# Six of 71 expert tiles are moved into the rope of the last rear iteration, in PSUM banks that the rope has already read

## The diff under test

Six expert tiles (GAP) are computed whole within the last rear iteration, after its projections and before the first scores. Their rows and the first four weight blocks are loaded by DMA from DRAM ahead of the rope, the other two within it; the weights of the other tiles are still copied on VectorE from SBUF. Their products stand in the five banks whose rope readers (`turn_a2_0` to `turn_a4_0`) come first, the bias of the down product is added by a fifth matmul against the identity, and VectorE adds the weighted results between the masks of the first and of the second scores. TensorE waits for these results ahead of `attend(0)`. GpSimd writes them back after `project1(0)`. The run of tiles has 65 instead of 71, and the plan covers 40 tiles instead of 36.

```diff
--- before.py
+++ after.py
@@ -109,9 +109,10 @@
 NTILE = (TOPK * NT + NE * (P - 1)) // P
 ROW = C + 2
 XG = 12
-AHEAD = 36
+GAP = 6
+AHEAD = 40
 LATER = max(AHEAD, NTILE - AHEAD)
-assert AHEAD % XG == 0 and 8 + 2 * NE <= AHEAD - XG and P * AHEAD + NE * (P - 1) <= TOPK * B * P * (T // P - 2)
+assert 6 + 2 * NE <= AHEAD - GAP - XG and P * AHEAD + NE * (P - 1) <= TOPK * B * P * (T // P - 2)
 
 
 def program(nc, a, out):
@@ -342,6 +343,14 @@
         s_experts = sem("s_experts")
         s_pad = sem("s_pad")
         s_tab, s_plan = sem("s_tab"), sem("s_plan")
+        near = carve(hid_both[:, 2048:4096], 2048)
+        gx, gh = near([P, GAP, ROW]), near([P, 2, 512])
+        gxT = gated[:, 1, :].rearrange("p (k c) -> p k c", k=4)
+        s_grows = sem("s_grows")
+        s_gw = [sem(f"s_gw{j}") for j in range(GAP)]
+        s_gt, s_gxt, s_gup = sem("s_gt"), sem("s_gxt"), sem("s_gup")
+        s_ggelu, s_gdown, s_gy = sem("s_ggelu"), sem("s_gdown"), sem("s_gy")
+        s_gback = sem("s_gback")
         s_xg = [sem(f"s_xg{k}") for k in range(XG)]
         s_w1 = sem("s_w1")
         s_tp, s_xt = sem("s_tp"), sem("s_xt")
@@ -775,9 +784,15 @@
                 tp.free(k, f"res3_{pr}")
 
             tp.skip_bank()
+            if tp.tiles:
+                tp.tiles.gap(tp)
             scores1(0)
             turn_k()
+            if tp.tiles:
+                tp.tiles.gap_results()
             scores1(1)
+            if tp.tiles and tp.me == "pe":
+                tp.eng.wait_ge(s_gy, GAP)
             attend(0)
             scores1(2)
             scale_v(2)
@@ -793,6 +808,7 @@
                 tp.where[new] = tp.where[old]
             project1(0)
             if tp.tiles:
+                tp.tiles.gap_back()
                 tp.tiles.begin(tp)
             tp.part = "pre"
             tp.do("dve", "inverse", ["sum_in"], lambda: nc.vector.reciprocal(sum_c, sum_c))
@@ -974,6 +990,11 @@
                 e.wait_ge(s_line["pe"], (NITER - 2) * dry.count["pe"] + dry.where["hid2_3"][1])
                 e.dma_start(w_dn, a["w_dn"].rearrange("e p m c -> p e (m c)")).then_inc(s_experts, 16)
             tiles = Tiles(e, me)
+            if me == "sp":
+                tiles.gap_rows()
+                e.wait_ge(s_line["pe"], (NITER - 2) * dry.count["pe"] + dry.where["down0"][1])
+                for j in range(4):
+                    tiles.gap_weights(j)
             run(NITER - 1, {"rear"}, tiles)
             experts(e, me, tiles)
 
@@ -997,17 +1018,17 @@
                     return table[0:1, LATER * row + j - AHEAD:LATER * row + j - AHEAD + 1]
 
                 def expert_of(j):
-                    return e.value_load(at(j, 0), min_val=0, max_val=NE - 1)
+                    return e.value_load(at(GAP + j, 0), min_val=0, max_val=NE - 1)
 
                 def wait(s, v):
                     if v > 0:
                         e.wait_ge(s, v)
 
                 def load(J, k):
-                    if XG * J + k == AHEAD:
+                    if GAP + XG * J + k == AHEAD:
                         e.wait_ge(s_line["scat"], 16 * TOPK * B * (NITER - 2))
                         e.wait_ge(s_pad, 16 * 2 * NE)
-                    r = e.value_load(at(XG * J + k, 1), min_val=0, max_val=NE * REGION + NE * P - P)
+                    r = e.value_load(at(GAP + XG * J + k, 1), min_val=0, max_val=NE * REGION + NE * P - P)
                     wait(s_back[k], 16 * J)
                     e.dma_start(x_g[:, k, :], rows[bass.ds(r, P), :]).then_inc(s_xg[k], 16)
 
@@ -1045,9 +1066,9 @@
 
                 def take_x(J, k):
                     j = XG * J + k
-                    early = j < AHEAD
-                    if j == AHEAD:
-                        e.wait_ge(s_xt, AHEAD)
+                    early = j < AHEAD - GAP
+                    if j == AHEAD - GAP:
+                        e.wait_ge(s_xt, AHEAD - GAP)
                     e.wait_ge(s_tp, j + 1)
                     wait(s_up, j - 3)
                     (nc.scalar.copy if early else nc.vector.tensor_copy)(
@@ -1084,6 +1105,126 @@
                          "dve": [(take_x, 3), (take_w, 3), (take_y, 0)], "pool": [(back, 0)]}[me]
                 return chain, dict(load=load, turn=turn, up=up, down=down, gelu=gelu, take_x=take_x, take_w=take_w,
                                    take_y=take_y, back=back)
+
+            def gap_expert(self, j):
+                return self.e.value_load(plan[0:1, j:j + 1], min_val=0, max_val=NE - 1)
+
+            def gap_rows(self):
+
+                e = self.e
+                e.wait_ge(s_plan, STEPS_PLAN)
+                e.wait_ge(s_line["scat"], 16 * TOPK * B * (NITER - 4))
+                for j in range(GAP):
+                    r = e.value_load(plan[0:1, AHEAD + j:AHEAD + j + 1], min_val=0, max_val=NE * REGION + NE * P - P)
+                    e.dma_start(gx[:, j, :], rows[bass.ds(r, P), :]).then_inc(s_grows, 16)
+
+            def gap_weights(self, j):
+
+                e = self.e
+                x = self.gap_expert(j)
+                if j > 3:
+                    e.wait_ge(s_gup, j - 3)
+                e.dma_start(w_now[:, j % 4, :], a["w_in"][bass.ds(x, 1)].rearrange("e p m -> p (e m)"))\
+                    .then_inc(s_gw[j], 16)
+
+            def gap(self, tp):
+
+                e, me = self.e, self.me
+                n = len(tp.held)
+                turns, up0, up1, down0, down1 = (banks[:, (n + i) % 8, :] for i in (3, 4, 5, 6, 7))
+                turns = turns.rearrange("p (k t) -> p k t", k=4)
+                ups = (up0, up1)
+
+                def turn(lo, hi):
+                    if lo == 0:
+                        e.wait_ge(s_grows, 16 * GAP)
+                        tp.wait("turn_a2_0")
+                    else:
+                        e.wait_ge(s_gxt, lo)
+                    for j in range(lo, hi):
+                        ins = nc.tensor.transpose(turns[:, j % 4, :], gx[:, j, 0:C], ident[:, :])
+                    ins.then_inc(s_gt, hi - lo)
+
+                def up(j):
+                    if j < 2:
+                        tp.wait(("turn_a2_1", "turn_a3_0")[j])
+                    else:
+                        e.wait_ge(s_ggelu, j - 1)
+                    e.wait_ge(s_gxt, j + 1)
+                    e.wait_ge(s_gw[j], 16)
+                    for m in range(4):
+                        ins = nc.tensor.matmul(ups[j % 2][:, m * P:(m + 1) * P], w_now[:, j % 4, m * P:(m + 1) * P],
+                                               gxT[:, j % 4, :], start=True, stop=True, skip_group_check=True)
+                    ins.then_inc(s_gup, 1)
+
+                def down(j):
+                    if j == 0:
+                        e.wait_ge(s_experts, 48)
+                    if j in (0, 4):
+                        tp.wait("turn_a3_1" if j == 0 else "turn_a4_0")
+                    x = self.gap_expert(j)
+                    e.wait_ge(s_ggelu, j + 1)
+                    mms([(self.gap_down(j), gh[:, j % 2, m * P:(m + 1) * P],
+                          w_dn[:, bass.ds(x, 1), m * P:(m + 1) * P].rearrange("p o m -> p (o m)")) for m in range(4)]
+                        + [(self.gap_down(j), ident[:, :],
+                            w_in[:, bass.ds(x, 1), 512:512 + C].rearrange("p o m -> p (o m)"))]).then_inc(s_gdown, 1)
+
+                def take_x(lo, hi):
+                    e.wait_ge(s_gt, hi)
+                    if lo >= 4:
+                        e.wait_ge(s_gup, hi - 4)
+                    nc.scalar.copy(gxT[:, 0:hi - lo, :], turns[:, 0:hi - lo, :]).then_inc(s_gxt, hi - lo)
+
+                def gelu(j):
+                    x = self.gap_expert(j)
+                    e.wait_ge(s_gup, j + 1)
+                    if j >= 2:
+                        e.wait_ge(s_gdown, j - 1)
+                    for m in range(4):
+                        ins = nc.scalar.activation(gh[:, j % 2, m * P:(m + 1) * P], ups[j % 2][:, m * P:(m + 1) * P],
+                                                   ACT.Gelu, bias=b_in[:, bass.ds(x, 1), m], scale=2.0)
+                    ins.then_inc(s_ggelu, 1)
+                self.downs = (down0, down1)
+                if me in ("pe", "act"):
+                    e.wait_ge(s_plan, STEPS_PLAN)
+                if me == "sp":
+                    for j in range(4, GAP):
+                        self.gap_weights(j)
+                if me == "pe":
+                    turn(0, 4)
+                    up(0)
+                    for j in range(GAP):
+                        if j + 1 < GAP:
+                            up(j + 1)
+                        if j == 0:
+                            turn(4, GAP)
+                        down(j)
+                if me == "act":
+                    take_x(0, 4)
+                    for j in range(GAP):
+                        gelu(j)
+                        if j == 1:
+                            take_x(4, GAP)
+
+            def gap_down(self, j):
+                return self.downs[j // 4][:, P * (j % 4):P * (j % 4) + P]
+
```

(33 more changed lines are left out.)

## What the kernel has to compute

```python
q = _apply_rope(q, cos, sin)          # x * cos + concat([-x2, x1]) * sin
k = _apply_rope(k, cos, sin)
...
gate_logits = jnp.einsum('bpd,de->bpe', x, W_gate)
top_w, top_idx = jax.lax.top_k(gate_logits, K)          # K = 2 of E = 8
top_w = jax.nn.softmax(top_w, axis=-1)
combine = jnp.einsum('bpke,bpk->bpe', jax.nn.one_hot(top_idx, E, dtype=x.dtype), top_w)
for e in range(E):
    h = jax.nn.gelu(jnp.einsum('bpd,dm->bpm', x, W_in[e]) + b_in[e], approximate=False)
    y = jnp.einsum('bpm,md->bpd', h, W_out[e]) + b_out[e]
    out = out + combine[..., e, None] * y
x = _layernorm(x + out)
```

## Baseline

| what | value |
|---|---|
| time, median of 3 (lowest to highest) | 1356.87 us (1351.4 to 1357.7) |
| the profiled execution, its own time | 1355.54 us |
| its span in the trace | 1353.6 us |
| mean granted TensorE clock | 0.969 of full |
| PE busy | 1227.6 us (91%) |
| DVE busy | 934.2 us (69%) |
| ACT busy | 647.2 us (48%) |
| POOL busy | 475.7 us (35%) |

### Its profile

How to read it: one execution, slowest core, us unless ns; L and a number is a source line. 1 busy time by engine, 2 the same in 40 slices (tenths; PEclk the granted TensorE clock), 3 DMA queues, 4 the chain that set the end, 5 groups by cost and what they waited for, 6 DMA issues and landing times. The chain is left out here.

```text
span 1353.6 us, 44683 instructions
## 1 busy us (share of the span) xinstructions
PE 1227.6 (91%) x16735; PEld 752.5 (56%) x16735; DVE 934.2 (69%) x1967; ACT 647.2 (48%) x1330; POOL 475.7 (35%) x516
## 2 busy tenths in 40 slices
PE   6799999999999987999999999999999995799990
PEld 4345444544444542356566564756656463699990
DVE  6788887788887762266685858667585846675664
ACT  3366766666766675242432324242332422166664
POOL 7412111212111221024361625444261625466454
PEclk8899999999999997999999999999999998899995
DMA  6461122221122212330211304030130305123225
GB/s 202 133 214 50 49 53 58 54 56 50 48 53 58 54 25 52 113 92 2 81 41 31 91 15 107 0 108 15 43 85 0 94 2 162 24 61 98 71 61 192
DMA packets 80834, 94.74 MB, mean 70 GB/s; under 512 B 15744, under 2 KB 62848, under 8 KB 80560
## 3 DMA queue, kind: packets, MB, share of 16 engines
q1 hardware_dynamic: 74052, 78.49, 21.2%
q0 software_dynamic: 5472, 12.07, 2.9%
q10 hardware_dynamic: 1164, 2.11, 0.4%
HBM read 49.76 MB, written 22.56 MB: 53 GB/s over the span
## 5 line engine op out<-in xcount | busy, mean ns | idle before, releaser
L1721 DVE TENSOR_REDUCE arena<-banks 128x4 f32<-128x512 f32 (+3 forms) x336 | 343.2, 1066 | 81.7 <-PE banks L1483 77.4
L1655 ACT ACTIVATE arena<-banks 128x512 f32<-128x512 f32 x576 | 304.8, 603 | 152.2 <-PE banks L1483 147.2
L1483 PE MATMUL banks<-arena 99*32 99x512 bf16 (+7 forms) x6144 | 336.5, 330 | 21.4 <-ACT arena L1655 11.1
L1483 PEld LDWEIGHTS banks<-arena 96*32 96x32 bf16 (+1 forms) x6144 | 151.3, 97 | 185.8 <-ACT arena L1655 68.5
L480 PE MATMUL banks<-arena,h 128*128 128x512 f32 x512 | 226.7, 593 | 2.4 <-DVEq L406 1.0
L1856 POOL TENSOR_SCALAR_AFFINE_SELECT arena<-arena 128x512 f32<-128x512 f32 x128 | 79.8, 636 | 369.0 <-ACT arena L1655 367.4
L1550 PE MATMUL banks<-arena 128*32 128x512 f32 (+3 forms) x1536 | 154.0, 490 | 11.1 <-POOL arena L1856 10.9
L480 PEld LDWEIGHTS banks<-arena,h 128*128 128x128 f32 x512 | 94.7, 190 | 110.0 <-issue 105.0
L645 ACT ACTIVATE arena<-banks,sh 128x512 f32<-128x512 f32 x64 | 44.0, 687 | 218.3 <-PE banks L480 218.3
L684 POOL TENSOR_TENSOR arena<-arena,qdec 128x512 f32<-128x512 f32 x64 | 87.7, 1394 | 69.0 <-DVE arena L588 48.1
L1042 ACT ACTIVATE arena<-banks,b_in 128x128 f32<-128x128 f32 x284 | 81.3, 369 | 50.9 <-PE banks L1024 50.1
(11 more groups left out here) (191 smaller groups left out, 1745.3 us busy)
## 6 DMA issues: line engine op xcount, KB each, us to landing
arena<-arena SPq DMA_DIRECT2D x160, 128.0 KB, 2.8
arena<-k_parts SPq DMA_DIRECT2D x96, 96.0 KB
arena<-rows SPq DMA_DIRECT2D x71, 65.0 KB, 1.9
arena<-q_parts SPq DMA_DIRECT2D x64, 64.0 KB
k_parts<-arena SPq DMA_DIRECT2D x24, 128.0 KB, 3.6
q_parts<-arena POOLq DMA_DIRECT2D x24, 128.0 KB, 3.1
arena<-q_parts SPq DMA_DIRECT2D x32, 96.0 KB
arena<-in_xT SPq DMA_DIRECT2D x8, 256.0 KB, 5.3
```

The source lines that it names most:

```text
L1483: ins = nc.tensor.matmul(dst[c:c + 32, :], lhs[:, c:c + 32], rhs, start=start, stop=stop, skip_group_check=True)
L1655: nc.scalar.activation(pe_[:, s % NSLOT, :], score[s % NBANK], ACT.Exp, scale=SCALE0)\
L1721: nc.vector.tensor_reduce(mx[:, 1 if k0 else 0, qt, hs[0]:hs[-1] + 1], src, AX.X, ALU.max)\
```

## Measured

Run time went down by 0.85%.

| | before | changed |
|---|---|---|
| median (lowest to highest), us | 1357.05 (1351.4 to 1357.7) | 1344.06 (1341.14 to 1347.05) |
| ratio, 95% interval | | 0.9915 (0.989 to 0.9941) |
| span of the profiled run, us | 1353.6 | 1345.3 |
| mean granted TensorE clock | 0.969 | 0.975 |

The change makes the kernel faster by 0.85%, by the interval 0.6% to 1.1%.

What follows compares the result with a forecast made beforehand. TensorE was taken to bound the run of tiles, VectorE the last iteration's rope ahead of it. The sum was 1356.87 - 11.4 + 1.0 = 1346.5 us, with 1342 to 1352.5 in 8 of 10 cases.

Steps and rivals of the forecast that it cites:

- One tile in the run costs 1.90 us, so six give 11.4: In the run of tiles, bounded by TensorE: taking out six tiles of 1.90 us takes 11.4 us off the path.
- The hole holds the six tiles, with about 1.0 us over: In TensorE's 14.0 us idle time during the last rope: the six tiles end at about 1156.1, some 1.0 us late.
- TensorE kept working stays at full clock and gets about 1 us back: At the scores, before 1.99 us at half clock: the clock should stay full and give about 1 us back.
- VectorE's six results hold up the attention, 0.6 to 1 us lost in all: Ahead of attend(0): six results, 2.2 us together, move its start from 1160.48 to about 1161.1; 0.6 to 1 us lost.
- the 1.0 us that the sum took for lost: Up to attend(0): the loss of 0.6 to 1 us, entered in the sum as + 1.0 us.
- The strongest way to the other side: In the hole: half clock adds some 10 us, weight loads delay rope tables and swaps 2 us; about 1359 us; slower 0.06.
- The write-backs fall where GpSimd is free: On GpSimd: the write-backs of the moved tiles fall where it is free; no size given.

## Review

### Why the prediction was right

The forecast was 10.4 us less, 1346.5 us, within 1342 to 1352.5; measured were 1344.06 us, 13.0 us less by the medians, 0.9915 of before (0.989 to 0.9941).

The main cause is that six expert tiles were taken off a stretch where TensorE bounds the kernel and put into 14.0 us in which it waited for VectorE's rope. Two numbers show it. Between the start of the first attention product and the end of the last expert product the trace has 148.4 us instead of 159.7, 11.3 us less for six tiles of 1.90 us. And with the same six tiles held back until the rope had ended, all else equal, the kernel took 1362.2 us, 18 us more than with them in the hole and slower than before the change.

Point by point:

- **One tile in the run costs 1.90 us, so six give 11.4.** Right: 11.28 us by the trace. With three tiles in the rope instead of six, 5.75 us of it came back.
- **The hole holds the six tiles, with about 1.0 us over.** Right: the scores started 0.90 us after the rope's end (1158.36 against 1157.46), and the first down product came 3.8 us after the last projection where 4.3 were estimated. That us was not lost in the end: with none of the six tiles computed, the attention started 5.03 us after the rope's end, with them 5.04 us.
- **TensorE kept working stays at full clock and gets about 1 us back.** Right: the granted clock was 1.00 at 1147 us, where it had been 0.50, and the first scores took 1.07 us for 1.99. By the Trainium skill ("TensorE: Matmul & The Clock Gate", section "Loop structure matters more than you think") products that follow each other closely keep the clock up while VectorE works beside them, and a long wait between them drops it to half; the traces agree, 0.50 with the hole empty and 1.00 with it filled. What was not seen is what a half-filled hole does: with three tiles, TensorE was idle for 5.0 us behind them, the clock fell, and the attention started 5.95 us after the rope's end, with six tiles 5.04 us.
- **VectorE's six results hold up the attention, 0.6 to 1 us lost in all.** Right in mechanism, too high in size: TensorE waited 1.0 us for them, but they took 1.56 us, not 2.2, and the attention started 0.41 us later, counted from the first projection. Even that is not theirs. In the changed kernel's trace TensorE's clock came back to full 1.6 us later during the projections, which therefore ended 0.8 us later; counted from the end of the projections the attention started after 19.0 us, where it had been 19.3 us before the change. So the 1.0 us that the sum took for lost is, as far as these traces show, not lost to the moved tiles at all.
- **The strongest way to the other side: the clock falls in the thin start, and the weight loads hold up the rope's tables and swaps by 2 us.** The first half did not happen. The second did, and more than as put: the first rope product started 5.90 instead of 2.79 us after the first projection, as it waited for the sine table, queued behind six row loads and four weight blocks. But it cost nothing that can be seen. With the tables issued ahead of those loads the time was the same (1344.15 us), and from the end of the projections to the attention it took 19.0 us either way. VectorE's first rope products have gaps between them when they start early, and run without gaps when they start late.
- **The write-backs fall where GpSimd is free.** The trace agrees: they begin at 1174.64 us behind GpSimd's last scaling, and end 6.05 us before its next work, at 1188.00.

The forecast is 2.4 us above the measured median. The traces give 10.9 us up to the last product, close to the 10.4, but in part by luck: the 1.0 us of loss was not there, and 0.41 us of another origin, the clock during the projections, stood in its place. The two traces' whole spans differ by 8.3 us, as the changed kernel's was its slowest execution; where the rest of the medians' 13.0 us lies can't be seen in them, and the interval is 8.0 to 14.9 us.

### What to carry to other kernels

Where one stage is bounded by TensorE and an earlier one leaves it idle, whole units of the bounded stage can be moved into the idle time, and each is worth its full period (here 1.90 us) as long as the hole holds them; size the batch by start-up plus period against the hole, and look at which engine's results the next product waits for. Fill the hole to its end if there is work for it: an idle rest of 5.0 us let the clock fall just as an empty hole of 14 us did, and the products behind it ran at half. Before a difference of under a us between two traces is put down to the change, look at when the clock came back to full in each: here it moved the end of the projections, and the rest of the stage with it, by up to 1.6 us. Loads put ahead of a stage queue before that stage's own small tables; look at what the first instruction there waits for, and at whether the engine has gaps further down that take the delay up.

### What the runs showed of the hardware

- How soon the clock falls behind TensorE's last product differs from trace to trace (estimates from the mean of the us in which it fell). With the hole empty from 1141.14 us it read 0.61 in the 1146th us, so it fell 5.1 us after the last product; with none of the tiles computed it fell 4.6 us after it, with three tiles 4.3 us, and with the tiles held back behind the rope only 2.0 us: last product until 1141.85, 0.94 in the 1143rd us, 0.50 in the 1144th.
- The tiles' thin start, TensorE busy for 0.23 of the 1144th us and 0.68 of the 1147th, did not bring it down.
- The clock's return differs as much: during the same projections it came back 3.0 to 6.2 us after the first one in the six traces, and the projections' end moved with it by half of that, from 12.0 to 13.6 us.
- At half clock the 16 score products took 1.99 us and the 8 transposes of k 1.90 us; at full clock the scores took 1.07 us. An empty hole of 14 us so cost the work behind it as much as VectorE's six results cost, or more (5.03 us, and 5.43 us before the change, against 5.04 us from the rope's end to the attention).
